# Second layer of a two-layer transformer step: lora products ahead of outputs on VectorE, the first two loads of expert rows taken singly, the last chunk finished and stored in halves

## The chip, the cores and the metric

One core of one Trainium2 chip. The metric is device time in microseconds (us), the median of three runs. A profile of one further execution gives the trace; its engines are PE (TensorE, with PEld for its weight loads), DVE (VectorE), ACT (ScalarE), POOL (GpSimd) and SP (the queue that issues most DMAs).

## What is computed

The input is x of 4 x 1024 tokens with 128 features. Layer 0 is causal attention and a mixture of 8 experts; layer 1 samples values along a 14-row axis (16 heads, 4 points) and has a feed-forward with lora experts chosen by a top-2 gate. Cut to what matters:

```
xn = layernorm(x)
s  = causal_attention(xn)                 # layer 0
g  = silu(experts(xn))                    # each token goes to one of 8 experts
x  = x + s * g
xn = layernorm(x)                         # layer 1
s  = sampled(xn) @ W_out @ W_proj         # hat weights of 14 rows x 16 heads x 4 points
g  = silu(sum over e of gate[e] * (relu(xn @ wi.T + bi + lora_e(xn)) @ wo.T + bo))
x  = x + s * g
```

## The kernel before

All engines run programs written out by hand; their order is the order of the code, and they meet through semaphores. The order of work is: layer norm of all 32 tiles of 128 tokens; attention of batches 0 to 2; the expert rows (39 slots, two tiles ahead); attention of batch 3, woven together with the start of layer 1; then layer 1.

Layer 1 goes over 8 chunks of 4 tiles (512 tokens), c = 0 to 7, in pairs k = 0, 1 of a batch. Chunks 0, 1, 6 and 7 are written out, chunks 2 to 5 run in a loop. While PE works on chunk c, the other engines prepare chunk c + 1.

What each engine does for a chunk, with the lines that the change and the prediction touch:

- SP loads the expert rows of all chunks from memory into `g_tok`: 8 DMAs issued one behind the other (L426), and only then are their landings waited for and passed on as `g_ready` (L429, L430). Later it stores each finished chunk when `out_ready` has counted it (L433, L434).
- POOL forms x = x + s * g of layer 0: `gated(c)` multiplies the loaded rows with s into the buffer `gs` (L529), `mix_x(c)` adds them to x (L535); `deviation` (L449, L450) turns the variance that VectorE took (L1205, L1213) into the factor of the layer norm, which VectorE applies (L1219). For each chunk, POOL also weights sampling rows 0 to 3 (L549), adds their pairs (L553), does the same with rows 4 to 7 (L549, L553), then sums the points (L561), multiplies the gate with the samples (`product`, L568) and adds x (`finish`, L574).
- VectorE, at the head of a chunk, finishes the outputs of the chunk before (`outputs`, L1514: waits for the tanh of ScalarE and the samples of PE), then forms the two lora products (`lora_parts`, L1486 and L1488, from masks that PE has put into banks 5 and 4), then weights the last six sampling rows (L1496) and adds their pairs (L1500), takes the gate logits and points (`token_parts`, L1424 to L1438), the sums of the hidden layer (L1506), the choice of experts (`choices`), and the weights of the next chunk's points (`point_weights`, whose last step L1478 releases POOL's L549).
- PE transposes the normalised x of the next chunk (`xn_turn`, L1040); bank 4, into which it writes, must have been read by the second lora product (L1488). Then come the input products (L1111), the points and lora inputs (L1059, L1066), both lora products of the hidden layer (L1116, L1122), the sums (L1131), the output bias (L1136) and the output products (L1140), the samples (L1148).
- ScalarE copies the transposed x (L726), forms the hats of the last sampling rows (L750), the first relu (L789), and at the end of a chunk scales the output (L798) and takes its tanh (L803).

The last chunk ends like this, on the whole 4 tiles at a time: 32 output products (L1140), scaling and tanh on ScalarE, then on VectorE

```
dve.scalar_tensor_tensor(sampled, ff_tanh, 1.0, tiles_of(bank[1]), ALU.add, ALU.mult).then_inc(sampled_ready, 1)
...
dve.tensor_tensor(num, ff, sampled, ALU.mult).then_inc(num_ready, 1)
...
dve.tensor_tensor(result[1], num, x_tok[:, bass.ts(GROUPS - 1, GROUP), :], ALU.add).then_inc(out_ready, 1)
```

(L1514, L1561, L1564), and one store by SP.

## Time and profile before

| | |
|---|---|
| median of 3 runs | 426.67 us (425.85 to 427.89) |
| profiled execution | 423.78 us |
| its span, first to last instruction | 421.9 us |
| mean granted TensorE clock | 0.986 |
| busy share of PE, DVE, ACT, POOL | 88%, 71%, 61%, 56% |
| layer 1 in the span | from 214.06 us (first work on x) to the end |

The shares are means over stages with different limits. Layer 1 takes about half of the span; what holds there is read from the timelines of the engines and from what a waiting instruction was released by. In the rows, a line begins with its start in us from the start of the span and its duration in us; the bracket at the end of a line gives the idle time of the engine before it and what ended it.

### The profile page before, as it was taken

To read this page: it belongs to the slowest core of one execution; us is meant where nothing else is said; L and a number is where in the kernel's file an instruction comes from. 1 tells how busy PE (TensorE), PEld (TensorE's weight loads), DVE (VectorE), ACT (ScalarE), POOL (GpSimd) and SP (SyncE) were. 2 spreads that over 40 slices of the span, in tenths; PEclk is the share of its full clock that TensorE was granted. 3 is DMA by queue.
4 is the path that set the end of the run, shared out by engine and by line. 5 is a ranking of instruction groups with operands and counts; after the bars stand their busy time and mean duration, and the time that the engine had idled before them with its cause. 6 is when DMAs were issued, how large, how long until landed. Compare 5 with 4: busy or idle time off the path is not lost.

```text
span 421.9 us, 8679 instructions
## 1 busy us (share of the span) xinstructions
PE 370.3 (88%) x2209; PEld 277.9 (66%) x2210; DVE 299.7 (71%) x906; ACT 256.7 (61%) x570; POOL 234.3 (56%) x233
## 2 busy tenths in 40 slices
PE   0568989999979999999878895999989998999994
PEld 0457667677769999999657554575656655575744
DVE  2776788877755555555686999696969696977671
ACT  1586656666644434343453995495959778686942
POOL 1451400777725666665552246848686786858370
PEclk9999999999999999999996999899999999999999
DMA  8893020111125655664260000000100000000001
GB/s 254 318 198 48 2 90 12 45 46 49 50 74 165 196 188 181 200 189 148 65 168 0 2 0 1 2 25 0 29 0 26 1 25 0 19 6 0 26 0 50
DMA packets 33160, 30.54 MB, mean 72 GB/s; under 512 B 3073, under 2 KB 26370, under 8 KB 33010
## 3 DMA queue, kind: packets, MB, share of 16 engines
q1 hardware_dynamic: 28992, 22.15, 19.2%
q0 software_dynamic: 2272, 4.67, 3.2%
q10 hardware_dynamic: 1874, 3.45, 2.2%
q8 instruction: 9, 0.15, 0.2%
q14 instruction: 13, 0.11, 0.1%
HBM read 20.93 MB, written 9.34 MB: 72 GB/s over the span
## 4 chain that ended last, share of the span: by engine, by line
PE 36%; DVE 15%; issue 12%; ACT 12%; POOL 11%; DMA 10%; SPq 2%; DVEq 0%; POOLq 0%; ACTq 0%
POOL xs_sorted L487 8%; PE psum L989 6%; PE psum L997 6%; PE psum L1116 5%; DMA g_rows<-ys,row_token 5%; DMA x_tok<-in_x 4%; PE psum L1111 4%; ACT v_tok L740 3%; PE psum L1059 2%; ACT xn_tok L740 2%; PE psum L1140 2%; DVE xn_stage L1219 2%; PE psum L1122 2%; PE psum L930 1%; PE psum L906 1%
## 5 line engine op out<-in xcount | busy, mean ns | idle before, releaser
L504 POOL DMA_INDIRECT g_rows<-ys,row_token x39 | 41.4, 1061 | 24.5 <-issue 8.3
L487 POOL DMA_INDIRECT xs_sorted<-xn_tok,slot x32 | 35.4, 1107 | 34.5 <-DVE slot L1295 25.0
L669 ACT ACTIVATE score<-score,nmax 128x1024 f32<-128x1024 f32 (+7 forms) x32 | 24.8, 775 | 35.1 <-DVE nmax L1309 35.0
L997 PE MATMUL psum<-projT_sb,hT 128*128 x312 | 42.9, 281 | 0.0
L989 PE MATMUL psum<-xsT,g_all 128*128 128x128 f32 x312 | 42.4, 279 | 0.2
L930 PE MATMUL psum<-v_tok,probT 128*128 (+1 forms) x288 | 39.2, 282 | 1.2 <-DVE s_tok L1321 0.8
L712 ACT ACTIVATE xnT_stage<-psum 128x128 f32<-128x128 f32 x39 | 10.8, 278 | 46.6 <-PE psum L997 45.4
L989 PEld LDWEIGHTS psum<-xsT,g_all 128*128 128x128 f32 x312 | 37.8, 191 | 2.0 <-issue 1.3
L997 PEld LDWEIGHTS psum<-projT_sb,hT 128*128 128x128 f32 x312 | 37.8, 191 | 0.8 <-issue 0.2
L930 PEld LDWEIGHTS psum<-v_tok,probT 128*128 128x128 f32 x288 | 35.3, 194 | 3.9 <-DVE s_tok L1321 1.8
L789 ACT ACTIVATE projT_sb<-psum,cols 128x512 f32<-128x512 f32 x32 | 22.0, 687 | 24.8 <-PE psum L1116 24.7
L906 PE MATMUL psum<-xnT,qT 128*128 (+4 forms) x96 | 36.5, 489 | 0.4 <-ACT qT L636 0.4
L1357 DVE TENSOR_SCALAR h_relu<-psum 128x512 f32<-128x512 f32 x39 | 27.0, 692 | 11.6 <-PE psum L989 10.9
L1140 PE MATMUL psum<-woT_sb,projT_sb 128*128 128x128 f32 x256 | 30.7, 278 | 1.3 <-DVE projT_sb L1506 1.0
L1140 PEld LDWEIGHTS psum<-woT_sb,projT_sb 128*128 128x128 f32 x256 | 29.2, 192 | 3.4 <-DVE projT_sb L1506 3.2
L917 PE MATMUL psum<-cst,score 128*128 128x128 f32 x144 | 22.4, 284 | 8.8 <-ACT score L669 8.6
L1308 DVE CUSTOM_DVE_ANT_0 score<-score,hidden 128x1024 f32<-128x1024 f32 (+7 forms) x32 | 25.2, 787 | 6.1 <-DVE hidden L1306 6.1
L917 PEld LDWEIGHTS psum<-cst,score 128*128 128x128 f32 x144 | 16.5, 143 | 19.7 <-ACT score L669 13.6
L1116 PE MATMUL psum<-score,loraB_sb 128*128 128x512 f32 x64 | 29.0, 596 | 0.0
L1122 PE MATMUL psum<-xnT,loraB_sb 128*128 128x512 f32 x64 | 28.8, 592 | 0.0
L549 POOL TENSOR_TENSOR v_tok<-v_tok,score 128x1024 f32<-128x1024 f32 x8 | 18.9, 2357 | 15.6 <-DVE score L1478 15.6
L1364 DVE SCALAR_TENSOR_TENSOR ys<-xnT_stage,psum 128x128 f32<-128x128 f32 x39 | 11.2, 287 | 22.8 <-ACT xnT_stage L712 22.8
(202 smaller groups left out, 920.1 us busy)
## 6 DMA issues: line engine op xcount, KB each, us to landing
g_all<-in_fc SPq DMA_DIRECT2D x39, 256.0 KB, 2.8
xs_sorted<-zeros SPq DMA_DIRECT2D x1, 2515.5 KB, 16.1
xs<-xs_sorted SPq DMA_DIRECT2D x39, 64.5 KB, 2.3
x_tok<-in_x SPq DMA_DIRECT2D x4, 512.0 KB, 11.7
projT_sb<-in_projT ACTq DMA_DIRECT2D x1, 2048.0 KB, 11.0
g_all<-g_rows SPq DMA_DIRECT2D x8, 256.0 KB, 5.7
out<-probT SPq DMA_DIRECT2D x4, 256.0 KB, 2.3
out<-score SPq DMA_DIRECT2D x4, 256.0 KB, 2.3
```

The source lines that it names most:

```text
L487: pool.indirect_dma_start(out=xs_dram, out_offset=bass.IndirectOffsetOnAxis(ap=slot[:, i:i + 1], axis=0), in_=xn_tok[:, i, :], in_offset=N ...
L504: pool.indirect_dma_start(out=g_dram, out_offset=bass.IndirectOffsetOnAxis(ap=row_token[u][:, :], axis=0), in_=ys[u][:, :], in_offset=None ...
L906: ins = pe.matmul(score_banks(p)[:, k:k + w], qT[p % 2][:, :], xnT[:, bass.ds(b * SEQ + k, w)], start=True, stop=True)
L917: ins = pe.transpose(tile_of(turn_bank(p, k // 4), k % 4), tile_of(score[p % 4], k), ident)
L930: ins = pe.matmul(tile_of(bank[7], 0), tile_of(probT[p % 2], k), token_tile(v_tok, BT * b + k), start=(k == 0), stop=(k == j))
L989: ins = pe.matmul(tile_of(bank[2 + u % 2], k), tile_of(fc_stage[u], k), xsT[u % 2][:, :], start=True, stop=True)
L997: ins = pe.matmul(tile_of(bank[6 + u % 2], 0), tile_of(hT[u % 2], k), projT_sb[:, bass.ds(at + k * D, D)], start=(k == 0), stop=(k == HB - 1))
L1116: pe.matmul(bank[f], tile_of(loraB_sb, f), lora1T, start=False, stop=True, skip_group_check=True).then_inc(inter1_done, 1)
L1122: pe.matmul(bank[f], tile_of(loraB_sb, f), lora21T, start=False, stop=True, skip_group_check=True).then_inc(inter2_done, 1)
L1140: ins = pe.matmul(tile_of(bank[0], t), tile_of(hsum[f], t), woT_sb[:, f, :], start=False, stop=(f == FB - 1), skip_group_check=True)
L1308: steps.link(dve.tensor_tensor_reduce(row, row, hidden[:, 0:w], 1.0, FLOOR, ALU.add, ALU.max, top_of))
L1357: dve.tensor_scalar(h_relu[u % 2][:, :], bank[2 + u % 2], 0.0, None, ALU.max).then_inc(h_ready, 1)
```

## The change

On VectorE, the lora products of chunk c stand ahead of the outputs of chunk c - 1. SP loads the expert rows of chunk 0, waits for them and passes them on, then the same for chunk 1, and only then issues the other six loads. POOL does `gated(1)` before the first `deviation`, and `mix_x(1)` behind it. In the last chunk, PE puts the second half of the output products into bank 2 and of the samples into bank 3 and signals each half; ScalarE scales and takes the tanh by halves; VectorE first forms (tanh + 1) * ff from each half (gate), multiplies that with the samples (product) and adds x (result), in the order gate 0, product 0, gate 1, result 0, product 1, result 1; SP stores each half when it is there.

```diff
@@ sync
-            for c in range(GROUPS):
+            def load_g(c):
                 sp.dma_start(g_tok[:, GROUP * c:GROUP * c + GROUP, :],
                              g_dram[GROUP * c * P:GROUP * (c + 1) * P, :].rearrange("(i p) d -> p i d", p=P)).then_inc(g_gathered[c], 16)
-            for c in range(GROUPS):
+
+            def g_landed(c):
                 sp.wait_ge(g_gathered[c], 16)
                 sp.sem_inc(g_ready, 1)
-            with sp.Fori(0, BATCH) as b:
+
+            for c in range(2):
+                load_g(c)
+                g_landed(c)
+            for c in range(2, GROUPS):
+                load_g(c)
+            for c in range(2, GROUPS):
+                g_landed(c)
...
+            store(BATCH - 1, 0)
+            for half in range(2):
+                sp.wait_ge(out_ready, GROUPS + half)
+                sp.dma_start(out_rows[GROUPS - 1, :, 2 * half:2 * half + 2, :], result[1][:, 2 * half:2 * half + 2, :]).then_inc(out_stored[1], 16)
@@ gpsimd
             mixed(0)
+            gated(1)
             deviation(GROUPS)
-            mixed(1)
+            mix_x(1)
             deviation(GROUPS + 1)
@@ scalar
+            def last_tanhs(c):
...
+                for half in range(2):
+                    act.wait_ge(ff_done, c + 1 + half)
+                    for t in (2 * half, 2 * half + 1):
+                        ins = act.activation(ff[:, t, :], tile_of(bank[2 * half], t), ACT.Copy, scale=val_sum[1][:, t:t + 1])
+                    ins.then_inc(ff_gated, 1)
+                    act.wait_ge(ff_gated, c + 1 + half)
+                    act.activation(ff_tanh[:, 2 * half:2 * half + 2, :], ff[:, 2 * half:2 * half + 2, :], ACT.Tanh, scale=0.5).then_inc(ff_tanh_ready, 1)
@@ tensor
-            def feed_out(c):
+            def feed_out(c, last=False):
                 pe.wait_ge(hsum_ready, FB * c + 3)
-                pe.matmul(tiles_of(bank[0]), ones_bf[0:3, :], over(bo2_parts[0:3, :], GROUP), start=True, stop=False, skip_group_check=True)
+                for first, at in ((0, 0), (2, 2)) if last else ((0, 0),):
+                    pe.matmul(tiles_of(bank[at])[:, first:GROUP if first or not last else 2, :], ones_bf[0:3, :],
+                              over(bo2_parts[0:3, :], 2 if last else GROUP), start=True, stop=False, skip_group_check=True)
...
+                    if last and t == 1:
+                        ins.then_inc(ff_done, 1)
                 ins.then_inc(ff_done, 1)
...
+                    if last and t == 1:
+                        ins.then_inc(sampled_done, 1)
                 ins.then_inc(sampled_done, 1)
@@ vector
             def chunk(b, k, first=False, last=0):
                 c = 2 * b + k
+                lora_parts(c)
                 if not first:
                     outputs(c - 1)
-                lora_parts(c)
-                if not first:
                     sample_weights(c, k)
...
+            def gate_half(half):
+                part = slice(2 * half, 2 * half + 2)
+                dve.wait_ge(ff_tanh_ready, GROUPS + half)
+                dve.scalar_tensor_tensor(num[:, part, :], ff_tanh[:, part, :], 1.0, ff[:, part, :], ALU.add, ALU.mult).then_inc(last_gate_ready, 1)
...
+            gate_half(0)
+            product_half(0)
+            gate_half(1)
             dve.wait_ge(out_stored[1], 16 * BATCH)
-            dve.wait_ge(num_ready, GROUPS)
-            dve.tensor_tensor(result[1], num, x_tok[:, bass.ts(GROUPS - 1, GROUP), :], ALU.add).then_inc(out_ready, 1)
+            result_half(0)
+            product_half(1)
+            result_half(1)
```

VectorE at the head of chunk 6, right behind the loop (`score` from `hidden` is the last step of the point weights, `probT` the outputs of the chunk before, `score` and `xnT` from `psum` the two lora products, `v_tok` the weighting of the last sampling rows). Before:

```order
L1478 TENSOR_TENSOR score<-hidden,cat_rec 128x256 [waits pool_pairs_ready]
L1550 REGISTER_ALU
L1550 COMPARE_AND_BRANCH
L1514 SCALAR_TENSOR_TENSOR probT<-probT,psum 128x512 [waits sampled_done,ff_tanh_ready,num_ready]
L1486 TENSOR_TENSOR score<-psum,xnT 128x512 [waits inter2_done,mask1_done,loraT_ready]
L1488 TENSOR_TENSOR xnT<-psum,xnT 128x512 [waits mask21_done]
L1496 TENSOR_TENSOR v_tok<-v_tok,score 128x1536 [waits hat_ready,w_ready]
```

and after:

```order
L1517 TENSOR_TENSOR score<-hidden,cat_rec 128x256 [waits pool_pairs_ready]
L1588 REGISTER_ALU
L1588 COMPARE_AND_BRANCH
L1525 TENSOR_TENSOR score<-psum,xnT 128x512 [waits inter2_done,mask1_done,loraT_ready]
L1527 TENSOR_TENSOR xnT<-psum,xnT 128x512 [waits mask21_done]
L1553 SCALAR_TENSOR_TENSOR probT<-probT,psum 128x512 [waits sampled_done,ff_tanh_ready,num_ready]
L1535 TENSOR_TENSOR v_tok<-v_tok,score 128x1536 [waits hat_ready,w_ready]
```

The two lora products (L1486 and L1488 before, L1525 and L1527 after) have moved ahead of the instruction that waits for the tanh; the order around them is as it was. Chunks 1 to 5 and 7 begin in the same way.

POOL at the start of layer 1 (`xnT_stage` is `gs`, written by `gated`; `x_tok` is written by `mix_x`; `rstd` by `deviation`). Before:

```order
L529 TENSOR_TENSOR xnT_stage<-g_all,s_tok 128x512 [waits s_kept,g_ready]
L535 TENSOR_TENSOR x_tok<-x_tok,xnT_stage 128x512 [waits gs_ready]
L449 TENSOR_SCALAR rstd<-mv 128x4 [waits var_ready]
L450 TENSOR_TENSOR rstd<-rstd,cst 128x4 [waits pool_step]
L529 TENSOR_TENSOR xnT_stage<-g_all,s_tok 128x512 [waits x_mixed,s_kept,g_ready]
```

and after:

```order
L546 TENSOR_TENSOR xnT_stage<-g_all,s_tok 128x512 [waits s_kept,g_ready]
L552 TENSOR_TENSOR x_tok<-x_tok,xnT_stage 128x512 [waits gs_ready]
L546 TENSOR_TENSOR xnT_stage<-g_all,s_tok 128x512 [waits x_mixed,s_kept,g_ready]
L466 TENSOR_SCALAR rstd<-mv 128x4 [waits var_ready]
L467 TENSOR_TENSOR rstd<-rstd,cst 128x4 [waits pool_step]
```

The second multiplication of loaded rows (L529, after L546) has moved ahead of the two steps of the deviation.

VectorE at the end (`num` lies in `xnT`, the result in `score`). Before:

```order
L1500 TENSOR_TENSOR xnT<-xn_tok 128x768 [waits sums_ready,dve_step]
L1506 SCALAR_TENSOR_TENSOR projT_sb<-psum,neg_bi,projT_sb 128x512 [waits inter2_done] x4
L1514 SCALAR_TENSOR_TENSOR probT<-probT,psum 128x512 [waits sampled_done,ff_tanh_ready,num_ready]
L1561 TENSOR_TENSOR xnT<-probT 128x512 [waits sampled_ready,out_ready]
L1564 TENSOR_TENSOR score<-xnT,x_tok 128x512 [waits num_ready,out_stored1]
```

and after:

```order
L1539 TENSOR_TENSOR xnT<-xn_tok 128x768 [waits sums_ready,dve_step]
L1545 SCALAR_TENSOR_TENSOR projT_sb<-psum,neg_bi,projT_sb 128x512 [waits inter2_done] x4
L1599 SCALAR_TENSOR_TENSOR xnT<-probT 128x256 [waits ff_tanh_ready,out_ready]
L1605 TENSOR_TENSOR probT<-xnT,psum 128x256 [waits last_gate_ready,sampled_done]
L1599 SCALAR_TENSOR_TENSOR xnT<-probT 128x256 [waits ff_tanh_ready]
L1610 TENSOR_TENSOR score<-probT,x_tok 128x256 [waits sampled_ready,out_stored1]
L1605 TENSOR_TENSOR probT<-xnT,psum 128x256 [waits last_gate_ready,sampled_done]
L1610 TENSOR_TENSOR score<-probT,x_tok 128x256 [waits sampled_ready]
```

Three instructions of 512 columns have become six of 256, and the first of them waits for the tanh of two tiles alone.

## Rows read from the trace of the kernel before

**Rows 1.** Timeline of DVE in layer 1, chunks 4 to 6

```profile
336.31 1.95 DVE L1496 TENSOR_TENSOR v_tok<-v_tok,score 128x1536 f32<-128x1536 f32 x1 [2.75 <-ACT v_tok L750]
...
351.65 1.12 DVE L1219 TENSOR_SCALAR xn_stage<-x_tok,mv,rstd 128x128 f32 x4 [0.23 <-POOL rstd L450]
352.68 0.42 DVE L1478 TENSOR_TENSOR score<-hidden,cat_rec 128x256 f32<-128x256 f32 x1
354.30 0.69 DVE L1514 SCALAR_TENSOR_TENSOR probT<-probT,psum 128x512 f32<-128x512 f32 x1 [1.20 <-issue]
...
359.00 1.76 DVE L1496 TENSOR_TENSOR xn_tok<-xn_tok,score 128x1536 f32<-128x1536 f32 x1 [2.82 <-ACT xn_tok L750]
...
381.86 1.76 DVE L1496 TENSOR_TENSOR v_tok<-v_tok,score 128x1536 f32<-128x1536 f32 x1 [2.89 <-ACT v_tok L750]
```

**Rows 2.** Waits from 270 to 422 us: engine, line, released by: us, times, longest

```profile
PE psum L1040 <- DVE xnT L1488: 4.7, 5, 1.2
```

**Rows 3.** Timeline of POOL in layer 1, chunks 4 to 6

```profile
334.28 2.36 POOL L549 TENSOR_TENSOR v_tok<-v_tok,score 128x1024 f32<-128x1024 f32 x1
...
353.27 2.36 POOL L549 TENSOR_TENSOR xn_tok<-xn_tok,score 128x1024 f32<-128x1024 f32 x1 [1.66 <-DVE score L1478]
...
356.71 2.36 POOL L549 TENSOR_TENSOR xn_tok<-xn_tok,score 128x1024 f32<-128x1024 f32 x1
...
379.44 2.35 POOL L549 TENSOR_TENSOR v_tok<-v_tok,score 128x1024 f32<-128x1024 f32 x1
```

**Rows 4.** Chain that ended last, at SP's loads: start, us, what

```profile
208.52 0.39 SPq L426
...
213.97 0.02 SPq L430
```

**Rows 5.** The loads of line 426: time from issue to landing

```profile
DMA to landing us min/median/max: 2.7/5.7/7.1
```

**Rows 6.** Timeline of POOL at the start of layer 1

```profile
214.06 1.29 POOL L529 TENSOR_TENSOR xnT_stage<-g_all,s_tok 128x512 f32<-128x512 f32 x1 [6.95 <-SPq L430]
...
219.29 1.04 POOL L450 TENSOR_TENSOR rstd<-rstd,cst 128x4 f32<-128x4 f32 x1
...
221.68 1.26 POOL L535 TENSOR_TENSOR x_tok<-x_tok,xnT_stage 128x512 f32<-128x512 f32 x1
```

**Rows 7.** Timeline of DVE at the start of layer 1

```profile
214.38 1.39 DVE L1308 CUSTOM_DVE_ANT_0 score<-score,hidden 128x384 f32<-128x384 f32 x1 [0.18 <-DVE hidden L1306]
...
217.05 0.87 DVE L1205 BATCH_NORM_STATS2 stats<-x_tok 128x6 f32<-128x128 f32 x4 [0.29 <-POOL x_tok L535]
...
220.75 2.79 DVE L1219 TENSOR_SCALAR xn_stage<-x_tok,mv,rstd 128x128 f32<-128x128 f32 x4
```

**Rows 8.** Stretch 224 to 228 us: PE, PEld, DVE, ACT, POOL busy, granted clock, DMA share, GB/s

```profile
224.00:228.00 4.00, 3.82 (x17) 3.27 (x16) 2.83 (x15) 2.38 (x5) 0.03 (x1) 0.50 0.00 0
```

**Rows 9.** Timeline of PE: the points of chunk 0 and of chunk 2

```profile
227.15 2.71 PE L1059 MATMUL psum<-w_point_sb,xnT 128*128 128x200 f32 x8
...
267.40 1.52 PE L1059 MATMUL psum<-w_point_sb,xnT 128*128 128x200 f32 x8
```

**Rows 10.** Timeline of all engines at the end

```profile
410.93 3.84 PE L1140 MATMUL psum<-woT_sb,projT_sb 128*128 128x128 f32 x32
...
414.80 1.14 ACT L798 ACTIVATE probT<-psum,val_sum 128x128 f32<-128x128 f32 x4 [3.00 <-PE psum L1140]
...
415.98 0.63 ACT L803 ACTIVATE probT<-probT 128x512 f32<-128x512 f32 x1
...
416.17 0.39 PE L1148 MATMUL psum<-score,xn_stage 112*128 112x128 f32 x2
...
418.29 0.69 DVE L1564 TENSOR_TENSOR score<-xnT,x_tok 128x512 f32<-128x512 f32 x1
419.15 0.37 SPq L434 DMA_DIRECT2D out<-score  x1
```

**Rows 11.** The page's DMA issues: KB each, us from issue to landing

```profile
out<-score SPq DMA_DIRECT2D x4, 256.0 KB, 2.3
```

**Rows 12.** Stretch 420.2 to 420.4 us, columns as in rows 8

```profile
420.20:420.40 0.20, 0.00 (x0) 0.00 (x0) 0.00 (x0) 0.00 (x0) 0.00 (x0) 1.00 1.02 289
```

More of the change, by code:

```diff
@@ L310, in build @@
         out_stored = [sem(f"out_stored{b}") for b in range(2)]
+        last_gate_ready = sem("last_gate_ready")
         two_ahead = [xn_kept, xn_turned, xnT_ready, v_kept, y_kept]
@@ L424, in _, with store @@
                 sp.wait_ge(ys_stored[u], 16 * ((SLOTS - u + 3) // 4))
-            for c in range(GROUPS):
+            def load_g(c):
                 sp.dma_start(g_tok[:, GROUP * c:GROUP * c + GROUP, :],
                              g_dram[GROUP * c * P:GROUP * (c + 1) * P, :].rearrange("(i p) d -> p i d", p=P)).then_inc(g_gathered[c], 16)
-            for c in range(GROUPS):
+            def g_landed(c):
                 sp.wait_ge(g_gathered[c], 16)
                 sp.sem_inc(g_ready, 1)
-            with sp.Fori(0, BATCH) as b:
-                for k in range(2):
-                    sp.wait_ge(out_ready, 2 * b + k + 1)
-                    sp.dma_start(out_rows[bass.ds(2 * b + k, 1)].rearrange("c p i d -> p (c i) d"), result[k]).then_inc(out_stored[k], 16)
-            for k in range(2):
-                sp.wait_ge(out_stored[k], 16 + 16 * BATCH)
+            for c in range(2):
[5 more added lines that the diff above has]
+                g_landed(c)
+            def store(b, k):
+                sp.wait_ge(out_ready, 2 * b + k + 1)
+                sp.dma_start(out_rows[bass.ds(2 * b + k, 1)].rearrange("c p i d -> p (c i) d"), result[k]).then_inc(out_stored[k], 16)
+            with sp.Fori(0, BATCH - 1) as b:
+                for k in range(2):
+                    store(b, k)
+            store(BATCH - 1, 0)
+            for half in range(2):
+                sp.wait_ge(out_ready, GROUPS + half)
+                sp.dma_start(out_rows[GROUPS - 1, :, 2 * half:2 * half + 2, :], result[1][:, 2 * half:2 * half + 2, :]).then_inc(out_stored[1], 16)
+            sp.wait_ge(out_stored[0], 16 + 16 * BATCH)
+            sp.wait_ge(out_stored[1], 16 + 16 * (BATCH + 1))
         @block.gpsimd
@@ L823, in chunk @@
                     chosenT_out(c + 1)
-                ff_tanhs(c, k)
+                    ff_tanhs(c, k)
+                else:
+                    last_tanhs(c)
                 if last < 2:
@@ L1147, in sample @@
                     for half in range(2):
-                        ins = pe.matmul(tile_of(bank[1], t), tile_of(sumsT[half], t), row_out[0:RH + 1 - half, half * D:half * D + D],
+                        ins = pe.matmul(tile_of(bank[1 + 2 * (t // 2) if last else 1], t), tile_of(sumsT[half], t), row_out[0:RH + 1 - half, half * D:half * D + D],
                                         start=(half == 0), stop=(half == 1))
+                    if last and t == 1:
+                        ins.then_inc(sampled_done, 1)
                 ins.then_inc(sampled_done, 1)
@@ L1165, in chunk @@
                     sums_turn(b, k, last)
-                feed_out(c)
+                feed_out(c, last)
                 if first:
@@ L1171, in chunk @@
                     chosen_turn(c + 1)
-                sample(c)
+                sample(c, last)
                 if not last:
@@ L1556, in _, with product_half, result_half @@
             chunk(BATCH - 1, 1, last=2)
-            outputs(GROUPS - 1)
+            def gate_half(half):
+                part = slice(2 * half, 2 * half + 2)
+                dve.wait_ge(ff_tanh_ready, GROUPS + half)
+                dve.scalar_tensor_tensor(num[:, part, :], ff_tanh[:, part, :], 1.0, ff[:, part, :], ALU.add, ALU.mult).then_inc(last_gate_ready, 1)
+            def product_half(half):
+                part = slice(2 * half, 2 * half + 2)
+                dve.wait_ge(sampled_done, GROUPS + half)
+                dve.wait_ge(last_gate_ready, half + 1)
+                dve.tensor_tensor(sampled[:, part, :], num[:, part, :], tiles_of(bank[1 + 2 * half])[:, part, :], ALU.mult).then_inc(sampled_ready, 1)
+            def result_half(half):
+                part = slice(2 * half, 2 * half + 2)
+                dve.wait_ge(sampled_ready, GROUPS + half)
+                dve.tensor_tensor(result[1][:, part, :], sampled[:, part, :],
+                                  x_tok[:, GROUP * (GROUPS - 1) + 2 * half:GROUP * (GROUPS - 1) + 2 * half + 2, :], ALU.add).then_inc(out_ready, 1)
             dve.wait_ge(out_ready, GROUPS - 1)
-            dve.wait_ge(sampled_ready, GROUPS)
-            dve.tensor_tensor(num, ff, sampled, ALU.mult).then_inc(num_ready, 1)
+            gate_half(0)
+            product_half(0)
+            gate_half(1)
             dve.wait_ge(out_stored[1], 16 * BATCH)
-            dve.wait_ge(num_ready, GROUPS)
-            dve.tensor_tensor(result[1], num, x_tok[:, bass.ts(GROUPS - 1, GROUP), :], ALU.add).then_inc(out_ready, 1)
+            result_half(0)
+            product_half(1)
+            result_half(1)
 def kernel(L0_attn_x, L0_attn_WQ, L0_attn_WK, L0_attn_WV, L0_ffn_router_w, L0_ffn_expert_fc, L0_ffn_expert_proj,
```

7 lines of the change are left out of this document (5 added, 2 removed).

## The prediction

> **What bounds the kernel now.** The change touches layer 1 alone, so I read the timelines of the engines from 208 us on, then what each stopped instruction waited for, then the chain at both ends of the layer. In all, PE is the busiest engine, and at the head of every chunk it waits for VectorE: between 270 and 422 us the transposition L1040 is held five times by the second lora product L1488, for 4.7 us together, 1.2 at most [rows 2]. VectorE in its turn stands still ahead of L1514, 1.20 us in chunk 5, until ScalarE's tanh is there [rows 1]; only then do the lora products follow. It looks as if the order of three instructions cost 4.7 us.
>
> It does not, if one asks what VectorE and POOL do behind it. L1478 ends at 352.68 + 0.42 = 353.10 and POOL begins L549 at 353.27 [rows 1, 3]. POOL then runs L549, L553 and L549 again, the last from 356.71 to 359.07 [rows 3]. VectorE's next large step, L1496, starts at 359.00, released by ScalarE [rows 1]. It has two inputs in SBUF, and where POOL's second L549 still runs, it is held: in chunk 4 POOL ends at 334.28 + 2.36 = 336.64, and L1496, though started at 336.31, takes 1.95 instead of 1.76 and ends at 338.26, 1.62 after POOL [rows 1, 3]. So L1496 cannot end before POOL's end + 1.62. In chunk 5 that is 360.69 against 360.76 as it ran; in chunk 6, 379.44 + 2.35 + 1.62 = 383.41 against 383.62 [rows 1, 3].
>
> From L1496 to the next L1478 VectorE waits for PE nowhere; its only marked wait there is 0.23 us for POOL's deviation, ahead of L1219 [rows 1]. L1478 releases POOL again. **This ring of VectorE and POOL carries the chunk's period, and PE's wait ahead of L1040 is mostly its slack.**
>
> **The change, part by part.**
>
> *Lora products first.* Two instructions of about 0.7 us move ahead of one; nothing is added, and no DMA moves. L1488 can end 1.2 us earlier in chunk 5, PE starts L1040 when its input products are done, ScalarE's hats follow, and L1496 is free to start up to 1.2 us earlier. There it meets POOL's second L549. What is left is the distance to the ring: 0.07 us in chunk 5 and 0.21 in chunk 6; in chunks 1 to 4 nothing, since there L1496 ended at POOL's bound already (chunk 4 is the row). PE then waits later instead, at its output products, for the hidden sums that VectorE forms behind L1496. Sum: **-0.28**. Ends: 0 and -4.7, the whole wait. What queues behind the moved wait: L1514 now comes last of the three, and its readers are ScalarE and POOL, which need it many microseconds later, and PE's fourth input product, about 1.3 us behind the start of L1040; L1514 lasts 0.69 [rows 1], so I cost that at nothing. If the tanh came more than half a microsecond later, PE would stop there.
>
> *Loads taken singly.* Before, SP issues all eight loads from 208.52 on and gets to the first `g_ready` only at 213.97 [rows 4], though a load can land 2.7 us after its issue [rows 5]. Singly, chunk 0 is passed on at about 208.5 + 2.7 + 0.1 = 211.3, so POOL's first `gated` can start 2.8 us before its 214.06 [rows 6]. Chunk 1 lands at about 214. The other six loads come some 5 us later, which costs nothing: the next reader is POOL some 40 us on, and if that cover were gone each late microsecond would count.
>
> *But the earlier start buys little,* because VectorE reaches its first reader, the statistics L1205, at a fixed place of its attention work and waits there only 0.29 us [rows 7]. Against that, POOL and VectorE stop each other here too: L1219 takes 2.79 us beside L529 and L535 where it takes 1.12 in the loop [rows 7, 1], 1.67 lost to two POOL steps, 0.84 each; L1308 with 384 columns takes 1.39 beside L529 [rows 7]. In the new order POOL's `gated(0)`, `mix_x(0)` and `gated(1)`, three steps of about 1.29 [rows 6], fall beside the mask work of attention, and only `mix_x(1)` beside L1219. So one step of four moves from L1219 (0.84 saved) into the masks (up to 1.29 paid), and the first two move from a place where the second one mostly fell beside work that it doesn't stop to one where both meet a 768-column mask step (up to 0.84 paid). The wait of 0.29 goes. Saved: 0.29 + 0.84 = 1.13. Paid: between nothing and 1.29 + 0.84 = 2.1; I take 1.4, two thirds, since mask steps fill most of VectorE's time there: **+0.3**. Ends: -1.96 (the wait and all of L1219's loss) and +3.2 (four steps of 1.29 each stop VectorE in full, 5.2, less the 1.96 that was paid before).
>
> *Last chunk by halves.* PE's work is the same; the extra bias product and weight load I cost at nothing, as the columns are the same in all. The products L1140 end at 410.93 + 3.84 = 414.77, the first half of them at 412.85 [rows 10]. ScalarE scales the first two tiles and takes their tanh by 413.9 and is idle again. For the second half: two scalings, half of 1.14, and a tanh of half the width, between 0.32 and 0.63, say 0.40 [rows 10]: 414.8 + 0.57 + 0.05 + 0.40 = 415.85. VectorE's six steps of 256 columns last about 0.42 each, as L1478 does [rows 1]. Product 0 needs half of the samples, product 1 all of them, 416.17 + 0.39 = 416.56 [rows 10]. Product 0 runs from about 415.7, gate 1 from 416.1, result 0 from 416.5, product 1 from 416.9, result 1, with a wait for the semaphore of the step before, from 417.4 to 417.8. Before, it was 418.29 + 0.69 = 418.98 [rows 10]: -1.2. The store: SP is free when the second half is there, as one issue lasts 0.37 [rows 10]. A store of 256 KB takes 2.3 us to land [rows 11], of which the data at 289 GB/s [rows 12] take 0.9. Half of that, 0.45, goes at best, nothing if the landing doesn't depend on size; I take 0.3, nearer to the rate that was seen. Together **-1.5**; ends -1.0 (tanh at its full 0.63, nothing from the store) and -1.65.
>
> **Sum** against the profiled execution: 423.78 - 0.28 + 0.3 - 1.5 = 422.3. That execution lies 2.9 below the median of the runs shown; the same -1.5 on the median of 426.67 gives **425.2**. A measurement of this kernel can tell about 0.5%, 2.1 us, from no change.
>
> **Rivals.**
>
> *PE sets the period.* Then all 4.7 us of waiting goes: 426.67 - 4.7 + 0.3 - 1.5 = 420.8. For it speaks PE's busy share; against it chunk 4, where L1496 was free before POOL was and the period did not follow PE. Chance 0.08.
>
> *The start of layer 1 gains.* POOL's steps, coming earlier, drop into VectorE's gaps and none stops it: -1.96 instead of +0.3, 422.9. For it: VectorE has waits between its small steps there, and part of its work reads PSUM, which POOL didn't stop. Against it: the masks are most of its time. Chance 0.15.
>
> *The clock.* From 224 to 228 us PE runs at a granted clock of 0.50, that is 1.2 GHz, after waits in the attention [rows 8], and the points of chunk 0 take 2.71 us instead of the 1.52 of chunk 2 [rows 9]; L1059 was on the path to the first chunk. If PE's waits are spread otherwise and the clock stays at 2.4 GHz, 1.19 goes: 424.0. Chance 0.15; the idle time moves but hardly shrinks.
>
> *Slower: POOL stops VectorE in attention.* One mechanism, at 211 to 222 us: each of the four POOL steps is held against a waiting mask step for its whole length, and everything behind follows, since VectorE leads this stretch. That is the end +3.2 above: 426.67 + 3.2 - 0.28 - 1.5 = 428.1. It makes the kernel slower from the point where the loss passes 1.8 us. The Trainium skill, page "SBUF — State Buffer", section "SBUF: two separate sides", has a rule that speaks against this change: the port pair that VectorE and GpSimd share is an exclusive lock, held by whoever starts first for the whole instruction while the other fully blocks. The trace agrees for L1496, which ended 1.62 after POOL whenever it came early. Chance 0.07, as the small gaps between mask steps take some of it.
>
> **How the numbers follow.** The likeliest case, 425.2, has 0.55; 0.04 of it lies below 424.5, by the spread of the tail term and the runs. Faster by over 0.5%: 0.08 + 0.15 + 0.13 of the clock's 0.15 + 0.04 = 0.40. Slower by over 0.5%, above 428.8: only the worst of the last rival, 0.04. Within 0.5%: 0.56. The range 422.6 to 427.2 takes in the likeliest case with its ends, the clock, and most of the gain at the start; it leaves out PE setting the period, the deepest of that gain and the slower case, some 0.2.
>
> **What would show it.** Right: L1040's wait for L1488 gone, but a new wait of about 1 us at L1136 or L1140 for the hidden sums, L1496 longer than 2 us in most chunks and ending about 1.62 after POOL, the period of a chunk within 0.2 us of what it was; POOL's first `gated` near 211.3, mask steps longer than before and L1219 near 1.9; the last result some 1.2 us earlier against the end of L1140. Wrong: chunk periods shorter by half a microsecond or more with L1496 starting after POOL; L1205 not later than before; no stretch of halved clock near 224 us; or a tail whose second half waits for SP.

## The result, and the profile after the change

The changed kernel takes 423.6 us (median of 20 runs, 420.55 to 425.51) where the kernel before takes 426.4 (20 runs, 424.62 to 428.62): ratio 0.9933, 95% interval 0.9916 to 0.9951, that is -2.8 us. The forecast was -1.5. The profiled execution of the changed kernel took 422.35 us with a span of 420.5; against that of before the difference is only -1.43, so the two have to be compared stage by stage. I take four marks that every kernel of this case has: VectorE's copy into `cat_bias` at the end of the experts, the start of each chunk's `weight` step (L1478 before, L1517 after), the start of the last chunk's output products (L1140 before, L1175 after), and the end of the span. From mark to mark, before and after: copy to first weights 35.73 and 34.61; the seven periods of the weights 156.75 and 156.59; last weights to last output products 14.72 and 14.72; from there to the end 10.97 and 8.94. The copy itself came 1.91 later (203.73 and 205.64), in a part that the change doesn't touch. With the later copy the four differences add up to the difference of the spans: 1.91 - 1.12 - 0.16 - 2.03 = -1.40.

The end, timeline of all engines of the changed kernel, and behind it the page's row on the two half stores [rows 10, 11]:

```profile
411.56 3.84 PE L1175 MATMUL psum<-woT_sb,projT_sb 128*128 128x128 f32 x32
413.74 0.62 ACT L831 ACTIVATE probT<-psum,val_sum 128x128 f32<-128x128 f32 x2 [1.30 <-PE psum L1175]
...
415.44 0.62 ACT L831 ACTIVATE probT<-psum,val_sum 128x128 f32<-128x128 f32 x2 [0.63 <-PE psum L1175]
...
416.10 0.42 ACT L834 ACTIVATE probT<-probT 128x256 f32<-128x256 f32 x1
...
416.33 0.42 DVE L1605 TENSOR_TENSOR probT<-xnT,psum 128x256 f32<-128x256 f32 x1 [0.99 <-PE psum L1185]
...
416.67 0.42 DVE L1599 SCALAR_TENSOR_TENSOR xnT<-probT 128x256 f32<-128x256 f32 x1
...
417.00 0.42 DVE L1610 TENSOR_TENSOR score<-probT,x_tok 128x256 f32<-128x256 f32 x1
417.34 0.41 DVE L1605 TENSOR_TENSOR probT<-xnT,psum 128x256 f32<-128x256 f32 x1
417.45 1.16 SPq L451 DMA_DIRECT2D out<-score  x2
417.79 0.43 DVE L1610 TENSOR_TENSOR score<-probT,x_tok 128x256 f32<-128x256 f32 x1
...
out<-score SPq DMA_DIRECT2D x2, 128.0 KB, 1.8
```

The last result ends at 418.22, 6.66 behind the start of the output products; before it was 418.98 - 410.93 = 8.05. From there to the span's end pass 2.28 us instead of 2.92; half a store lands in 1.8 instead of 2.3.

The loop, timelines of VectorE and of POOL in chunk 5 of the changed kernel, and PE's waits for VectorE from 270 us on [rows 1 to 3]:

```profile
353.59 0.42 DVE L1517 TENSOR_TENSOR score<-hidden,cat_rec 128x256 f32<-128x256 f32 x1
354.10 0.69 DVE L1525 TENSOR_TENSOR score<-psum,xnT 128x512 f32<-128x512 f32 x1
...
355.30 0.68 DVE L1553 SCALAR_TENSOR_TENSOR probT<-probT,psum 128x512 f32<-128x512 f32 x1
358.50 3.09 DVE L1535 TENSOR_TENSOR xn_tok<-xn_tok,score 128x1536 f32<-128x1536 f32 x1 [2.52 <-ACT xn_tok L768]
...
354.18 2.37 POOL L566 TENSOR_TENSOR xn_tok<-xn_tok,score 128x1024 f32<-128x1024 f32 x1 [1.66 <-DVE score L1517]
...
357.62 2.36 POOL L566 TENSOR_TENSOR xn_tok<-xn_tok,score 128x1024 f32<-128x1024 f32 x1
360.06 2.43 POOL L570 TENSOR_TENSOR xnT<-xn_tok 128x512 f32<-128x512 f32 x1
...
PE psum L1170 <- DVE projT_sb L1545: 6.2, 5, 2.1
PE psum L1175 <- DVE projT_sb L1545: 1.4, 5, 0.3
```

Counted from the start of the `weight` step (L1478 before, L1517 after), L1535 (L1496 before) starts 4.91 behind it instead of 6.32, lasts 3.09 instead of 1.76, and ends 8.00 behind it instead of 8.08: POOL's second L566 ends at 359.98 and L1535 at 361.59, 1.61 later. Of the 1.41 by which it starts earlier 0.08 is left at its end; the prediction had 0.07. The lock works the other way too: POOL's L570, 1.04 us by itself (at 356.63), is held to 2.43 by L1535. L1525 and L1553, with one input in PSUM, take their usual 0.69 and 0.68 beside POOL. The rule of the Trainium skill, "SBUF — State Buffer", section "SBUF: two separate sides", that the shared port pair is held for a whole instruction, agrees with both holds. PE's wait for the lora products (4.7 us) is gone, and 6.2 + 1.4 us of waiting for the hidden sums have come.

The start of layer 1: timelines of POOL, VectorE and PE of the changed kernel, and the window with the columns of rows 8 [rows 6 to 9]:

```profile
213.17 1.69 POOL L546 TENSOR_TENSOR xnT_stage<-g_all,s_tok 128x512 f32<-128x512 f32 x1 [4.16 <-SPq L432]
214.94 1.87 POOL L552 TENSOR_TENSOR x_tok<-x_tok,xnT_stage 128x512 f32<-128x512 f32 x1
217.43 1.30 POOL L546 TENSOR_TENSOR xnT_stage<-g_all,s_tok 128x512 f32<-128x512 f32 x1 [0.63 <-SPq L432]
...
213.90 1.77 DVE L1347 CUSTOM_DVE_ANT_0 score<-score,hidden 128x768 f32<-128x768 f32 x1 [0.19 <-DVE hidden L1345]
...
217.53 1.62 DVE L1347 CUSTOM_DVE_ANT_0 score<-score,hidden 128x384 f32<-128x384 f32 x1 [0.18 <-DVE hidden L1345]
...
220.05 0.86 DVE L1244 BATCH_NORM_STATS2 stats<-x_tok 128x6 f32<-128x128 f32 x4
...
223.74 1.69 DVE L1258 TENSOR_SCALAR xn_stage<-x_tok,mv,rstd 128x128 f32<-128x128 f32 x4
...
229.04 1.62 PE L1092 MATMUL psum<-w_point_sb,xnT 128*128 128x200 f32 x8 [0.30 <-ACT xnT L744]
...
224.00:228.00 4.00, 3.50 (x15) 2.86 (x15) 3.18 (x12) 1.50 (x6) 0.57 (x1) 0.58 0.11 30
```

Against the copy into `cat_bias`, the first gated step comes 2.80 earlier, the statistics 1.09 later (14.41 instead of 13.32), and the normalisation, 1.69 long instead of 2.79, ends where it ended. What makes the statistics late is VectorE's masks (L1308 before, L1347 after): with 768 columns one takes 1.77 beside POOL's first step, where before it took 0.96 ahead of POOL's start (at 212.00), and with 384 columns one takes 1.62 instead of 1.39 [rows 7]. A stretch of half clock is still there, but from 228 to 230 us the granted clock is 0.99: the points of chunk 0 run at 2.4 GHz and take 1.62 instead of 2.71.

### The profile page after: what moved, and what is told of

Read it like the earlier page. It is cut to its first block, busy times and chain, and to the rows that moved or that the text cites. A ratio compares the mean times of both kernels' runs of the same rounds, so it can differ in the third digit from the quotient of the medians.

```text
span 420.5 us, 8679 instructions
## 1 busy us (share of the span) xinstructions
PE 371.8 (88%) x2210; PEld 281.3 (67%) x2211; DVE 305.6 (73%) x909; ACT 257.6 (61%) x571; POOL 234.9 (56%) x233
## 4 chain that ended last, share of the span: by engine, by line
PE 43%; DVE 23%; POOL 10%; DMA 10%; issue 9%; ACT 4%; SPq 1%; DVEq 0%; POOLq 0%; ACTq 0%
POOL xs_sorted L504 8%; PE psum L1175 7%; PE psum L1022 7%; PE psum L1030 6%; PE psum L1144 4%; DMA g_rows<-ys,row_token 4%; DMA x_tok<-in_x 4%; PE psum L1185 3%; DVE projT_sb L1545 3%; PE psum L1155 2%; PE psum L1149 2%; DVE xn_tok L1535 2%; DVE score L1347 2%; DVE v_tok L1535 2%; DMA xs<-xs_sorted 2%
## 5 line engine op out<-in xcount | busy, mean ns | idle before, releaser
L1022 PE MATMUL psum<-xsT,g_all 128*128 128x128 f32 x312 | 44.0, 287 | 0.0
L1022 PEld LDWEIGHTS psum<-xsT,g_all 128*128 128x128 f32 x312 | 39.3, 198 | 1.6 <-issue 1.2
L1175 PE MATMUL psum<-woT_sb,projT_sb 128*128 128x128 f32 x256 | 32.3, 287 | 1.8 <-DVE projT_sb L1545 1.8
L1175 PEld LDWEIGHTS psum<-woT_sb,projT_sb 128*128 128x128 f32 x256 | 30.8, 201 | 4.1 <-DVE projT_sb L1545 3.9
L1347 DVE CUSTOM_DVE_ANT_0 score<-score,hidden 128x1024 f32<-128x1024 f32 (+7 forms) x32 | 26.2, 820 | 6.1 <-DVE hidden L1345 6.1
L724 ACT ACTIVATE hT<-h_relu 128x512 f32<-128x512 f32 x39 | 24.3, 624 | 6.3 <-DVE h_relu L1396 6.0
```

Of the source, the lines that this page charges most:

```text
L1022: ins = pe.matmul(tile_of(bank[2 + u % 2], k), tile_of(fc_stage[u], k), xsT[u % 2][:, :], start=True, stop=True)
L1175: ins = pe.matmul(tile_of(bank[2 * (t // 2) if last else 0], t), tile_of(hsum[f], t), woT_sb[:, f, :], start=False, stop=(f == FB - 1), sk ...
L1347: steps.link(dve.tensor_tensor_reduce(row, row, hidden[:, 0:w], 1.0, FLOOR, ALU.add, ALU.max, top_of))
```

## The experiments

The stages of all kernels, each from its one profiled execution, as above; "five periods" are those from chunk 2 to chunk 7, none of which was lengthened by half clock. The ratio is to the kernel before on the same chip. The clock is the mean granted clock over all runs of a row (before: 0.9821, 0.9835 and 0.9838 on three chips, 35, 31 and 13 runs).

| kernel | median us | ratio, 95% interval | mean clock | copy to weights | seven periods | five periods | to products | to the end |
|---|---|---|---|---|---|---|---|---|
| before | 426.4 | | 0.982 to 0.984 | 35.73 | 156.75 | 111.35 | 14.72 | 10.97 |
| changed | 423.6 | 0.9933 (0.9916 to 0.9951) | 0.9877 | 34.61 | 156.59 | 111.21 | 14.72 | 8.94 |
| e1 | 426.9 | 1.0013 (0.9991 to 1.0035) | 0.9819 | 35.21 | 156.46 | 111.09 | 16.21 | 10.98 |
| e2 | 426.2 | 0.9973 (0.9949 to 0.9997) | 0.9887 | 35.25 | 157.23 | 111.34 | 14.72 | 10.94 |
| e3 | 424.9 | 0.9950 (0.9928 to 0.9971) | 0.9841 | 35.17 | 157.42 | 111.37 | 14.72 | 8.96 |
| e4 | 428.97 | 1.0034 (1.0012 to 1.0056) | 0.9863 | 35.31 | 162.37 | 112.27 | 14.73 | 8.94 |
| e5 | 422.64 | 0.9940 (0.9917 to 0.9964) | 0.9860 | 35.19 | 154.80 | 109.20 | 16.40 | 8.93 |
| e6 | 422.66 | 0.9942 (0.9918 to 0.9967) | 0.9893 | 34.39 | 157.72 | 112.48 | 14.79 | 8.92 |
| e7 | 424.86 | 0.9987 (0.9968 to 1.0007) | 0.9835 | 36.33 | 156.76 | 111.38 | 14.72 | 10.98 |
| e8 | 423.99 | 0.9982 (0.9960 to 1.0005) | 0.9832 | 34.71 | 157.13 | 111.36 | 14.72 | 10.97 |
| e9 | 418.31 | 0.9809 (0.9784 to 0.9835) | 0.9848 | 36.21 | 151.41 | 106.49 | 16.35 | 8.99 |
| e10 | 416.34 | 0.9779 (0.9755 to 0.9804) | 0.9900 | 35.15 | 149.78 | 105.17 | 14.72 | 8.96 |
| e11 | 423.48 | 0.9933 (0.9906 to 0.9959) | 0.9880 | 36.33 | 156.71 | 111.34 | 14.72 | 8.92 |
| e12 | 423.47 | 0.9935 (0.9911 to 0.9958) | 0.9905 | 35.17 | 156.47 | 111.09 | 16.35 | 8.90 |

**e1, the lora products first, alone.**

```diff
             def chunk(b, k, first=False, last=0):
                 c = 2 * b + k
+                lora_parts(c)
                 if not first:
                     outputs(c - 1)
-                lora_parts(c)
-                if not first:
                     sample_weights(c, k)
```

> The lora products ahead of the outputs on VectorE, alone; loads, POOL's order and the last chunk as before. Ring theory (VectorE and POOL carry the period): -0.3 us against before, between 0 and -0.5; PE's wait at its transposes goes, about 6 us of waiting at its output products comes; the distance between two chunks' first POOL multiplication stays 22.8. Rival (PE sets the period): -4.7 us, 0.6 to 0.7 less per chunk, and no new wait on PE.

The periods do as the ring theory says: 111.09 instead of 111.35, and PE waits 6.0 us at its bias product. The time does not fall (+0.6 by the ratio, -0.4 to +1.5), and the profile shows one reason: in chunk 6 the moved wait is a single one of 1.72 us, the clock falls to half behind it, and the output products take 5.33 us. That is the 16.21 instead of 14.72 in the table. No kernel with the old order (before, e2, e3, e6, e7, e8, e11) has half clock there; their products take 3.84. Neither theory had it. The interval of the runs holds the forecast of -0.3 as well.

**e2, the start of layer 1 alone.**

```diff
-            for c in range(GROUPS):
-                sp.dma_start(g_tok[:, GROUP * c:GROUP * c + GROUP, :],
...
-            for c in range(GROUPS):
-                sp.wait_ge(g_gathered[c], 16)
-                sp.sem_inc(g_ready, 1)
+            for c in range(2):
+                load_g(c)
+                g_landed(c)
+            for c in range(2, GROUPS):
+                load_g(c)
+            for c in range(2, GROUPS):
+                g_landed(c)
...
             mixed(0)
+            gated(1)
             deviation(GROUPS)
-            mixed(1)
+            mix_x(1)
```

> Loads of chunks 0 and 1 singly and POOL's new order at the start of layer 1, alone. Prediction on record: +0.3 us. Theory after reading the changed kernel's profile: mask steps on VectorE lose about 1.1 to POOL and the normalisation there gets about 1.1 back, so 0 by itself; and if PE's stretch at half clock near 224 us is shorter than before, about -1.1. Rival (POOL's early start gains): -2.0, with a normalisation near 1.2 us and mask steps as before. Rival (the clock has nothing to do with it): 0 in the runs although the profiled execution shows a shorter stretch.

The first weights come 35.25 behind the copy, as in e1 (35.21) and e3 (35.17), which have the old start: the path gains nothing. (These are single profiles: the first weights lie at 34.39 to 36.33 in the nine with the new start and at 35.17 to 35.73 in the three with the old one.) The statistics are later (15.05; e1 13.84, e3 13.87) and the normalisation shorter (1.69; 2.78 and 2.77). The runs gain 1.2 us all the same (0.1 to 2.2), with a higher clock. Inside its 12 runs the highest clock goes with the shortest times: four runs at 0.994 have a mean of 424.65 us, five at 0.984 one of 426.58; but the three at 0.988 to 0.990 have 426.81, so this alone gives no price.

**e3, the last chunk alone:** the change's hunks on `last_tanhs`, `feed_out`, `sample`, the half steps of VectorE and the half stores; loads, POOL's order and `lora_parts` as before.

```diff
-            outputs(GROUPS - 1)
+            gate_half(0)
+            product_half(0)
...
+            for half in range(2):
+                sp.wait_ge(out_ready, GROUPS + half)
+                sp.dma_start(out_rows[GROUPS - 1, :, 2 * half:2 * half + 2, :], result[1][:, 2 * half:2 * half + 2, :]).then_inc(out_stored[1], 16)
```

> The last chunk finished and stored by halves, alone. Prediction on record: -1.5 us (1.2 at the last result, 0.3 in the store). Theory after the changed kernel's profile: -2.0 (1.4 at the last result, 0.6 from issue to the end, as half a store lands sooner). Rival (the split costs PE or ScalarE time elsewhere): -1.0 or less.

-2.1 us by the ratio (1.2 to 3.1), and 8.96 to the end; nothing else moves but the second period, 0.7 longer in its profile (from 54 to 74 us behind the copy its granted clock is 0.83, in the kernel before 0.91). The three parts alone add up to 0.6 - 1.2 - 2.1 = -2.7; the whole change measured -2.8.

**e4, POOL's multiplications taken over by VectorE,** ahead of the lora products:

```diff
+            def early_rows(c, k):
+                rows_of = sample_rows(k, 0, 8)
+                dve.wait_ge(w_ready, c + 1)
+                dve.wait_ge(hat_ready, len(ROW_PARTS) * c + 2)
+                dve.tensor_tensor(rows_of.rearrange("p (r m) -> p r m", m=M), rows_of.rearrange("p (r m) -> p r m", m=M),
+                                  over(weight, 8), ALU.mult).then_inc(rows_weighed, 1)
...
                 c = 2 * b + k
+                early_rows(c, k)
                 lora_parts(c)
...
                 if part == 0:
-                    pool.wait_ge(w_ready, c + 1)
-                pool.wait_ge(hat_ready, len(ROW_PARTS) * c + part + 1)
-                steps.link(pool.tensor_tensor(rows_of.rearrange("p (r m) -> p r m", m=M), rows_of.rearrange("p (r m) -> p r m", m=M),
-                                              over(weight, last - first), ALU.mult))
+                    pool.wait_ge(rows_weighed, c + 1)
```

> The changed kernel, with the first eight rows of every chunk's sample weights multiplied by VectorE in one step of 2048 columns, right behind the weights, instead of by POOL in two steps; POOL only adds the pairs. Ring theory: POOL's 4.7 us in the ring become about 2.2 on VectorE, the third part of the rows is free to start when ScalarE's hats are there, and the period falls by 0.7 to 1.0 us a chunk until PE's waits (about 1 us a chunk) are used up: -4 to -6 us against the changed kernel, -7 to -9 against before. Rival (PE or ScalarE sets the period): within 0.5 us of the changed kernel. Rival (POOL's additions now stop VectorE as long): 0 to -1 against the changed kernel.

All theories missed: it became slower. The waits of PE and the timeline of VectorE show why (here L1532 is the new step, L1523 and L1525 the lora products, L1541 the third part of the rows, L1071 PE's transposition):

```profile
PE psum L1071 <- DVE xnT L1525: 11.8, 6, 5.5
...
361.65 2.29 DVE L1532 TENSOR_TENSOR xn_tok<-xn_tok,score 128x2048 f32<-128x2048 f32 x1
363.86 0.68 DVE L1523 TENSOR_TENSOR score<-psum,xnT 128x512 f32<-128x512 f32 x1
...
367.95 1.76 DVE L1541 TENSOR_TENSOR xn_tok<-xn_tok,score 128x1536 f32<-128x1536 f32 x1 [2.22 <-ACT xn_tok L766]
```

The lora products are 2.29 later, PE's transposition waits for them, ScalarE's copy of it comes late, and behind that copy on ScalarE stands the hat for which L1541 waits. L1541 itself runs unstopped (1.76), so POOL's hold was gone; the slack of PE's wait, about a microsecond a chunk, was overdrawn. Of the 5.8 us by which the seven periods grew, 4.7 lie in the first two: PE's longest wait, 5.5 us, is in the second.

**e5,** the same step behind the lora products, **and e6,** as e5 with the outputs first again:

```diff
                 lora_parts(c)
+                early_rows(c, k)
                 if not first:
                     outputs(c - 1)
```

> As e4, but VectorE's step of 2048 columns stands behind the two lora products instead of ahead of them, so that PE's transposition does not wait for it. Ring theory: the third part of the rows ends about 1.2 us earlier in the chunk than in the changed kernel, and the period falls until PE's waits (1.1 us a chunk in the changed kernel) are used up: -3 to -6 us against the changed kernel, 417.5 to 420.5. Rival (something else than POOL's multiplications sets the period, PE or ScalarE): within 0.7 us of the changed kernel, 423 to 424.3. Rival (POOL's additions hold VectorE's third part): -1 to -2.

> As e5 with the one difference that the outputs go ahead of the lora products again, as before the change. If the reorder is worth little only because POOL's multiplications stand behind it, it must be worth more here: e6 above e5 by 3 us or more (0.5 us a chunk and up), with PE's wait at its transposes back. Rival (the reorder is worth nothing in any case): e6 within 0.7 us of e5.

e5 misses: -2.6 us by the ratio, no better than the change itself. Its five periods are 2.0 shorter (109.20), three of them by 0.55 to 0.97, two longer by 0.13 and 0.23. The new step delays the outputs (L1559), and PE's last input products (L1142) wait for those, 4.4 us in all; in chunk 7 it is 1.25, the weights there come early, and 1.7 of the 2.0 are gone before the output products (16.40). In chunk 5:

```profile
357.45 0.68 DVE L1559 SCALAR_TENSOR_TENSOR probT<-probT,psum 128x512 f32<-128x512 f32 x1
...
358.18 1.13 PE L1142 MATMUL psum<-xnT_stage,wiT_sb 128*128 128x512 f32 x2 [0.91 <-DVE probT L1559]
```

The five periods of e6 are 3.3 us longer than those of e5 (112.48), with PE's wait at the transposition back at 4.7 us in all: the reorder is worth some 0.65 a chunk where POOL's multiplications are gone, and 0.05 where they are not. In the medians the two are equal, as the rival of e6's expectation has it. From the first weights to the last output products e5 is 1.3 us shorter in the profiles, 2.9 in the periods less 1.6 in chunk 7; why the runs (10 and 6) show none of it stays open. The mean clock of e6's runs is the higher one, 0.9893 against 0.9860.

**e7 and e8, the two parts of the start singly** (e7 the first block of e2's diff, e8 the second):

> Chunks 0 and 1 loaded singly, alone, with POOL's old order. By the rows of the changed kernel: gated(0) starts near 7.5 us behind the copy of cat_bias instead of 10, the second mixing still waits for the first deviation and falls beside the normalisation (2.8 us), and the first weights come at 35.2, as without it: 0 us. If the mean granted clock over the runs rises from 0.982 to 0.988 here, the earlier first step is what spares PE the half clock, and the time is -1.0; if it stays at 0.982, POOL's new order is what does it.

> POOL's new order alone (the second gated step ahead of the first deviation), all eight loads still issued together. The second step then moves from beside the normalisation into the mask steps, 10 to 15 us behind the copy of cat_bias: normalisation 1.7 to 2.8, first weights at 35.2, 0 us. If the mean granted clock over the runs rises from 0.982 to 0.988 here and not with the loads alone, the place of the second step spares PE the half clock and the time is -1.0; rival: neither part alone raises it.

Neither raises the clock (0.9835 and 0.9832, as before on that chip), and neither can be told from no change: -0.6 us (-1.4 to +0.3) and -0.8 (-1.7 to +0.2). Their sum is near e2's -1.2, so the times don't exclude that each part gives some of it without the clock.

**e9 and e10, POOL relieved without delaying PE.** e9 is e4's new step behind the outputs (the first piece). e10 (all three) lets POOL keep rows 4 to 8, part 1, which it multiplies while VectorE reads PSUM, and gives VectorE rows 0 to 4:

```diff
                 lora_parts(c)
                 if not first:
                     outputs(c - 1)
+                early_rows(c, k)
+                if not first:
                     sample_weights(c, k)
...
-                rows_of = sample_rows(k, 0, 8)
+                rows_of = sample_rows(k, 0, 4)
...
-                for part in range(2):
+                for part in (1, 0):
                     sample_weights(c, k, part)
```

> As e5, but VectorE's step of 2048 columns stands behind the lora products and the outputs, so that neither PE's transposition nor its last input product waits for it. Ring theory: the third part of the rows then starts behind POOL's first addition and ends about 0.7 us earlier in the chunk than in the changed kernel; the seven chunk periods together 152 to 154 us instead of 156.6, and the time -3 to -4.5 against the changed kernel unless a new stretch of half clock takes it back. Rival (the ring does not set the period): 156 and more.

> The changed kernel with the first four rows of each chunk multiplied by VectorE behind the outputs; POOL multiplies rows 4 to 8 meanwhile and adds the pairs. Ring theory: POOL's multiplication lies beside VectorE's three PSUM steps, which it does not stop, and the third part of the rows ends about 1.2 us earlier than in the changed kernel: seven periods together 149.5 to 153 us instead of 156.6, -4 to -7 us, as far as PE's waits of about 1.1 us a chunk reach. Rival (PE sets the period): 156 and more, and within 0.7 us of the changed kernel. Rival (a longer single wait on PE is followed by half clock): periods as the ring theory says, but a late stretch of half clock takes 1.5 us or more back.

Both gain: seven periods of 151.41 and 149.78 us instead of 156.59, and e10, at 416.34 us, is 7.1 below the changed kernel on the same chip (e12); both gain a little more than was expected. e10's timelines of VectorE and POOL in chunk 5 (L1537 the new step, L1546 the third part, L567 and L573 POOL's multiplication and additions), and PE's waits for VectorE from 270 us on:

```profile
352.16 1.46 DVE L1537 TENSOR_TENSOR xn_tok<-xn_tok,score 128x1024 f32<-128x1024 f32 x1
354.76 2.36 DVE L1546 TENSOR_TENSOR xn_tok<-xn_tok,score 128x1536 f32<-128x1536 f32 x1 [1.15 <-ACT xn_tok L771]
...
350.17 2.37 POOL L567 TENSOR_TENSOR xn_tok<-xn_tok,score 128x1024 f32<-128x1024 f32 x1 [1.66 <-DVE score L1520]
352.61 2.90 POOL L573 TENSOR_TENSOR xnT<-xn_tok 128x512 f32<-128x512 f32 x2
...
PE psum L1178 <- DVE projT_sb L1556: 0.3, 1, 0.3
PE psum L1173 <- DVE projT_sb L1556: 0.2, 1, 0.2
```

Of 7.6 us that PE waited for VectorE, 0.5 are left, and the bound is PE: from 290 to 380 us it is busy for 89.98 of 90.00 us (85.54 in the kernel before, 86.67 in the changed one). The ring theory's period came true; e9 lost 1.6 us of it to half clock behind a wait of 1.41 in chunk 6 (16.35).

**e11, the change with VectorE's order undone, and e12, the changed kernel again.** The edit of e11 is e1's diff read backwards.

> The changed kernel with VectorE's order undone (outputs ahead of the lora products again); loads, POOL's order and the last chunk as changed. Ring theory: +0.3 us against the changed kernel, 156.75 us for the seven periods. Rival (the moved wait costs clock): -0.3 to -1 against the changed kernel, and no stretch of half clock behind chunk 6.

> The changed kernel itself, beside the others of this call: -2.8 us against before, as measured first. Its second profile shows what of the stretches of half clock belongs to the kernel and what to the single execution: if the saving at the points of chunk 0 belongs to it, they take 1.6 us again; the period of chunk 5 is 22.4 and that of chunk 6 22.8 in any case.

Over the runs the two can't be told apart: 423.48 and 423.47 us, from 6 and 8 runs, with intervals of some 1 us to each side. In the profiles e11's five periods are 0.25 longer, as the ring says, and e12 loses 1.6 in chunk 6. That this takes the gain back in most executions is not shown, as the mean clock of e12's runs is not the lower one (0.9905 against 0.9880). The points of chunk 0 take 1.62 again in e12, but so they do in e3 and e8, without the whole new start. PE's bias product and output products there, and the window behind the wait (PE's busy time, then the granted clock), of e12:

```profile
392.20 0.38 PE L1170 MATMUL psum<-bo_parts,ones_bf 3*128 3x512 bf16 x1 [1.73 <-DVE projT_sb L1545]
392.86 5.47 PE L1175 MATMUL psum<-woT_sb,projT_sb 128*128 128x128 f32 x32 [0.27 <-DVE projT_sb L1545]
...
392.00:396.00 4.00, 3.52 (x21) 0.78 0.01 4
```

The same rows of the first profile of the changed kernel, and then of e11:

```profile
392.69 0.39 PE L1170 MATMUL psum<-bo_parts,ones_bf 3*128 3x512 bf16 x1 [1.70 <-DVE projT_sb L1545]
393.35 3.84 PE L1175 MATMUL psum<-woT_sb,projT_sb 128*128 128x128 f32 x32 [0.27 <-DVE projT_sb L1545]
```

```profile
394.61 0.39 PE L1170 MATMUL psum<-bo_parts,ones_bf 3*128 3x512 bf16 x1 [0.63 <-DVE projT_sb L1545]
395.26 3.84 PE L1175 MATMUL psum<-woT_sb,projT_sb 128*128 128x128 f32 x32 [0.27 <-DVE projT_sb L1545]
```

The same code with nearly the same wait ran once at full and once at half clock behind it.

## Why the prediction was right, and where it was not

**The bound, right.** That VectorE and POOL carry the period and that PE's 4.7 us are slack is shown from both sides: the reorder alone takes away 0.26 (111.35 to 111.09), and relieving POOL takes away 5.9 more (105.17 in e10) with PE's waits gone. The rival "PE sets the period" fell with e1.

**Lora products first, right in mechanism and size for the periods, incomplete for the time.** Forecast -0.28; measured -0.14 in the first profile, -0.26 in e1 and in e12. PE's wait moved to the place named. What failed is the step "PE then waits later instead" as a thing without a price: the waits of 0.80 and 0.64 in chunk 6 became one of 1.7 us, and in two of the three profiles with the reorder and POOL's work as it was (e1 and e12, not the first) the products behind it ran at 1.2 GHz and took 1.5 or 1.6 us more. Over the runs the part is worth nothing that they can tell (e1 against before, e11 against e12).

**The outputs costed at nothing, right as long as they follow the lora products at once.** e5 shows the other side: behind a step of 2.3 us, they stop PE for 0.38 to 1.25 a chunk.

**The start, the path mis-sized and the clock's rival undervalued.** Forecast +0.3, measured nothing: in e2 against e1 and e3 the first weights come at the same place within 0.1. What was paid was sized well: 1.4 less the wait of 0.29, and the statistics came 1.09 later in the first pair and 1.2 in e2. The term that was mis-sized is the normalisation's saving, put at 0.84: it measured 1.10 in the first pair (2.79 to 1.69) and 1.1 in e2. So neither rival on the lock came true. The rival of the clock, which had 0.15, came true in its sign: 0.9877 and 0.9905 over the runs instead of 0.982 to 0.984, and e2 (0.9887) shows that the start raises it. In the profiles this is seen near the stretch that the prediction named. From 10 to 30 us behind the copy the granted clock is 0.83, 0.91 and 0.83 in before, e1 and e3, and 0.83 in e7 and e8; of the nine kernels with the whole new start six have 0.91, two (e10, e12) 1.00, and one (e9) 0.83. That the shorter points in the first pair of profiles belong to it is not shown: e1 and e3, with the old start, had them short too (1.69 and 1.62), and e9, with the new one, had them at 3.04. For the clock it takes both parts (e7, e8); why, which pause of PE it spares, and how much of e2's 1.2 us it is, stays open.

**The last chunk, right in mechanism, mis-sized:** -2.03 for -1.5. The term "last result" measured 1.39 for 1.2: product 0 began 4.77 us behind the start of the output products, as forecast, and the steps behind it follow each other every 0.33 to 0.45 where 0.4 to 0.5 were put down. (The second tanh's sum gives 415.82, not 415.85; nothing hung on it.) The term "store" measured 0.64 for 0.3, beyond the 0.45 that was put down as the most: half the bytes landed 0.5 sooner, and the issue came 0.02 behind the last result instead of 0.17. Of the 1.3 us by which the gain was underrated 0.5 lie here and 0.3 at the start's path; that the clock is the rest is argued, not shown.

**The total, in part luck.** By the runs of the parts alone, the reorder, the start and the last chunk gave +0.6, -1.2 and -2.1 us where -0.28, +0.3 and -1.5 were forecast: the first miss, which the noise may account for, hides part of the others. And the case that came, faster by over 0.5% (0.67%), had 0.40, less than the 0.56 of a change within 0.5%.

**The median.** The forecast stood on the median of three runs, 426.67; that was near enough to the 426.4 of twenty. The profiled pair alone would have shown half the gain, since the changed kernel's execution came late to layer 1.

## What to carry to other kernels

A wait that ends on the busiest engine isn't yet the bound: follow the ring that releases it, and look there for two engines that stop each other; moving work between them (e10) was worth more than any order of the waits. When a wait is moved, ask whether two short ones become one long one on TensorE, and look at the granted clock behind it in more than one profile. Split a kernel's last step and its store where the engines behind it are idle: here every kernel that did so ended 2.0 us sooner.

## What the runs showed of the hardware that I had not expected

A store of 128 KB landed in 1.8 us and one of 256 KB in 2.3: the halving saved 0.5, about what 128 KB take at the 289 GB/s of rows 12 (0.45). A pause of 1.4 to 1.7 us on TensorE in chunk 6 was followed by half clock in e1, e9 and e12 and not in the first profile of the changed kernel; the mean granted clock of a kernel's runs is a property to compare like a time. And POOL's steps leave VectorE alone where one input is in PSUM (0.68 us beside a running L566), so a multiplication on POOL that is laid beside those, as in e10, costs VectorE nothing there.
